# Query and key parts placed by one SBUF-to-SBUF copy instead of a store to HBM and a load, in a two-layer gated attention kernel

### What does this kernel compute?

```python
# x (2, 512, 128), ctx (2, 77, 96)
x = x + tanh(g_xattn[0]) * xattn(layernorm(x), ctx, ...)      # 16 heads of 8, 77 keys
x = x + tanh(g_ffn[0]) * L0_ffn(layernorm(x), ...)            # the part the change touches
x = x + tanh(g_xattn[1]) * xattn(layernorm(x), ctx, ...)
x = x + tanh(g_ffn[1]) * moe(layernorm(x), ...)               # 64 experts, top 8

def L0_ffn(inputs, ew, act_w, We, be, Wq, Wk, Wv, Wo, ln_g, ln_b):
    nodes = {-1: inputs}
    for c in range(6):                                        # 6 nodes, each an attention
        in_q, in_k, in_v = (c - 1, snode, snode + nsrc // 2)  # keys of c = 0..4 from the input
        q = ew[c, 0] * (nodes[in_q] @ We[eq] + be[eq])
        k = ew[c, 1] * (nodes[in_k] @ We[ek] + be[ek])
        v = ew[c, 2] * (nodes[in_v] @ We[ev] + be[ev])
        o = mha(q, k, v, Wq[c], Wk[c], Wv[c], Wo[c])          # 8 heads of 16
        nodes[c] = act_w[c] * o + q
    return layernorm(nodes[5], ln_g, ln_b)
```

### Which lines change?

The two HBM buffers and the steps that store to them (`qw`, `kw`) go. The remaining step (`qr`, `kr`) copies each of the six blocks straight from the tile of parts to 16 partitions of the operand of the scores, one DMA for each block. In the scheduler, the durations of these steps and of the bulk loads are changed, the selection constants `R` follow the last of the `f` loads, and `BY_DVE`, `X_BY_ACT`, `TURNS` and `LIFT` have new values, so that the order on every engine is another.

```diff
-    ('F', 2, 0), ('F', 4, 0), ('F', 2, 1), ('F', 5, 0), ('F', 1, 1), ('X', 0, 0), ('F', 1, 3), ('X', 0, 3), ('F', 0, 2), ('F', 2, 3), ('F', 0, 0),
-    ('X', 0, 1), ('F', 1, 2), ('X', 1, 0), ('F', 0, 3), ('F', 2, 2), ('X', 0, 2), ('F', 1, 0), ('F', 3, 0), ('F', 0, 1),
+    ('F', 3, 0), ('F', 5, 0), ('F', 0, 0), ('F', 2, 0), ('F', 1, 1), ('F', 0, 1), ('X', 0, 0), ('F', 0, 3), ('F', 2, 1), ('X', 1, 0), ('X', 0, 3),
+    ('F', 0, 2), ('F', 2, 3), ('F', 1, 0), ('F', 4, 0), ('F', 1, 2), ('X', 0, 2), ('F', 1, 3), ('X', 0, 1), ('F', 2, 2),
...
-                work[('kw',) + k], work[('kr',) + k] = [('SP', 1.4, 1.4), dma(2.0, 2.8) if w > 128 else dma(.6, 1.4)], [('SP', .4, .4), dma(4.4, 5.3) if w > 128 else dma(1.3, 2.9)]
+                work[('kr',) + k] = [('SP', 1.5, 1.5), dma(3.0, 4.2) if w > 128 else dma(.9, 2.2)]
...
-        work['load_f', c] = [('SP', .9, .9), dma(1.25, 4.6)]
+        work['load_f', c] = [('SP', .9, .9), dma(1.7, 2.2)]
...
-            work['qw', 'F', c, t], work['qr', 'F', c, t] = [('SP', 1.4, 1.4), dma(.6, 1.35)], [('SP', .4, .4), dma(.8, 2.3)]
+            work['qr', 'F', c, t] = [('SP', 1.5, 1.5), dma(.9, 2.2)]
...
-        return [('load_f', a[0] - 1)] if a[0] else []
+        return [('load_f', a[0] - 1)] * bool(a[0])
+    if k == 'load_sel' and a[0] == 'R':
+        return [('load_f', NN - 1)]
...
-                elif k == 'qw':
...
-                    sp.dma_start(to[0:3].rearrange("b p t -> p b t"), QP[n][:, 0:1, :].broadcast_to([P, 3, P])).then_inc(sem_, 16)
-                    W('q_split_Pool', made)
-                    sp.dma_start(to[3:5].rearrange("b p t -> p b t"), QP[n][:, 1:2, :].broadcast_to([P, 2, P])).then_inc(sem_, 16)
-                    sp.dma_start(to[5], QP[n][:, 2, :]).then_inc(sem_, 16)
...
-                    sp.dma_start(qa(c, t)[0:96, :, :].rearrange("p h t -> p (h t)"), qd[slot].rearrange("b (d h) t -> (b d) (h t)", d=16)).then_inc(sems['q_in%d' % slot], 16)
-                elif k == 'kw':
...
+                    W('q_hi_Pool', made)
+                    for part in range(3):
+                        if part == 1:
+                            W('q_split_Pool', made)
+                        for block in (m for m in range(len(QPART)) if QPART[m] == part):
+                            sp.dma_start(qa(c, t)[16 * block:16 * block + 16, :, :], QP[n][:, part, :]).then_inc(sem_, 16)
...
+                    W('k_hi_Pool', made)
+                    for part in range(3):
+                        if part == 1:
+                            W('k_split_Pool', made)
+                        for block in (m for m in range(len(KPART)) if KPART[m] == part):
+                            sp.dma_start(ka(c)[16 * block:16 * block + 16, :, lo:lo + w], KP[:, part, lo:lo + w]).then_inc(sem_, 16)
```

More of the change, by code:

```diff
@@ L66 @@
 SCALED = [c for c in range(NN) if c]
-X_BY_ACT = [(0, 0, 0), (0, 0, 1), (0, 1, 0), (0, 1, 2), (0, 1, 3), (0, 2, 0), (0, 3, 0), (0, 3, 3), (1, 0, 0), (1, 0, 1)]
+X_BY_ACT = [(0, 0, 0), (0, 0, 2), (0, 1, 0), (0, 1, 1), (0, 1, 2), (0, 1, 3), (0, 2, 0), (0, 2, 3), (0, 3, 0), (0, 3, 1), (0, 3, 2), (1, 0, 0), (1, 0, 1)]
 HALVES = [(3, 0), (4, 0), (5, 0)]
@@ L146, in phase @@
         return 'F%d' % s_[2 if s_[0] in ('kx', 'ks') else 1]
-    if s_[0] in ('qw', 'qr') and s_[1] == 'F':
+    if s_[0] == 'qr' and s_[1] == 'F':
         return 'F%d' % s_[2]
@@ L154, in parts_used @@
 def parts_used(kind, c, t):
-    return ('qx', kind, c, t, 1) if (c, t) in FAST else ('qw', kind, c, t)
+    return ('qx', kind, c, t, 1) if (c, t) in FAST else ('qr', kind, c, t)
 def last_of(kind, *step):
@@ L293, in needs @@
         return [node_made(*a), ('prep', a[0]), biases(a[0])]
-    if k in ('qx', 'qw'):
+    if k in ('qx', 'qr'):
         return [query_step(*a[0:3])] + ([('load_sel', 'Q')] if k == 'qx' else []) + ([('qx',) + a[0:3] + (a[3] - 1,)] if k == 'qx' and a[3] else [])
-    if k == 'qr':
-        return [('qw',) + a]
     if k == 's' and a[0] == 'X':
@@ L342, in needs @@
         return [('ks',) + a[0:3], ('load_sel', 'K')] + ([('kx',) + a[0:3] + (0,)] if a[3] else [])
-    if k in ('ks', 'kw'):
-        return [({'ks': 'kb', 'kw': 'ks'}[k],) + a]
+    if k == 'ks':
+        return [('kb',) + a]
     if k == 'kr':
         kind, c, t = a
-        return [('kw',) + a] + [last_of('F', 'st', 'F', *u) for u in UNITS if u[0] == c - NK]
+        return [('ks',) + a] + [last_of('F', 'st', 'F', *u) for u in UNITS if u[0] == c - NK]
     if k == 'vb':
@@ L431 @@
 LOADED = {('ls', 'X0', 0): 3.5, ('ls', 'X0', 1): 6.3, ('ls', 'X0', 2): 6.3, ('ls', 'X0', 3): 6.3, ('kb', 'X', 0, -1): 5.0, ('xT', 'X0', 0): 5.3, ('xv', 0): 8.4, ('tg',): 8.6, ('xb', 0, 0): 7.0,
-          ('load_f', 0): 6.7, ('load_sel', 'K'): 6.7, ('load_sel', 'Q'): 6.7, ('load_sel', 'R'): 6.7, ('bz',): 8.6, ('prep', 0): 14.5, ('prepb', 0): 14.5, ('xv', 1): 17.0, ('kb', 'X', 1, -1): 17.0}
+          ('load_f', 0): 6.7, ('load_sel', 'K'): 6.7, ('load_sel', 'Q'): 6.7, ('bz',): 8.6, ('prep', 0): 14.5, ('prepb', 0): 14.5, ('xv', 1): 17.0, ('kb', 'X', 1, -1): 17.0}
@@ L437 @@
 ]
-UNIT_STEPS = ('qx', 'qw', 'qr', 's', 'mp', 'mT', 'st', 'pv', 'otc', 'otT', 'ctxT')
+UNIT_STEPS = ('qx', 'qr', 's', 'mp', 'mT', 'st', 'pv', 'otc', 'otT', 'ctxT')
 LIFT = {
[12 rows of a table removed]
-    'load_f 1': -37.2, 'load_f 2': 2.5, 'load_f 3': -81.2, 'load_f 4': -13.8, 'load_f 5': -8.6, 'load_moe': -5.5, 'load_moe ': 173.0,
[3 rows of a table removed]
-    'load_sel': -40.9, 'load_sel ': -2.2, 'load_sel K': 12.4, 'load_sel Q': -8.9, 'load_sel R': -2.8, 'load_sel_e': -1.8, 'load_sel_e ': -54.1,
[15 rows of a table removed]
-    'prep F5': 4.8, 'prepB': -51.7, 'prepB ': 30.3, 'prepT': 4.4, 'prepb': 3.7, 'prepb 0': -21.9, 'prepb 5': -15.2, 'prepb F0': -3.7, 'prepb F5': -3.7,
[23 rows of a table removed]
[11 rows of a table added]
+    'load_f': -33.2, 'load_f ': -27.0, 'load_f 0': 23.2, 'load_f 1': -4.4, 'load_f 2': -25.4, 'load_f 3': -2.2, 'load_f 4': 2.6, 'load_f 5': -3.3,
+    'load_moe': -28.5, 'load_moe ': -1.0, 'load_moe 0': 0.4, 'load_moe 1': -15.7, 'load_moe 11': -2.7, 'load_moe 12': -26.9, 'load_moe 13': -0.2,
+    'load_moe 15': 0.3, 'load_moe 16': 0.1, 'load_moe 17': -18.4, 'load_moe 18': -25.3, 'load_moe 19': -31.9, 'load_moe 2': 2.4, 'load_moe 20': -21.8,
+    'load_moe 21': 17.4, 'load_moe 22': 15.0, 'load_moe 23': -15.4, 'load_moe 3': 46.5, 'load_moe 4': -29.5, 'load_moe 5': -8.8, 'load_moe 6': -0.4,
+    'load_moe 7': 5.8, 'load_moe 8': -102.6, 'load_moe 9': 24.4, 'load_sel ': -9.1, 'load_sel K': -21.3, 'load_sel Q': -0.4, 'load_sel_e': -38.8,
[14 rows of a table added]
+    'prep 4': 8.5, 'prep 5': 101.8, 'prep F0': 3.1, 'prep F1': -6.9, 'prep F2': 20.2, 'prep F3': 12.7, 'prep F4': 137.9, 'prepB': 1.2, 'prepB ': -81.3,
[23 rows of a table added]
@@ L684, in q_parts_used @@
             return written(('qx', 'F', c, t, 1)), ('qx', 'F', c, t, 1)
-        return 'q_out%d' % q_slot(c, t), ('qw', 'F', c, t)
-    def k_out(key):
-        return 'k_out%d%d' % (key[1], key[2] + 1)
+        return q_in(c, t)
     def k_in(key):
@@ L723, in signals @@
             own['DVE' if s_ in BY_DVE else 'ACT'] = [(copied(s_[1:])[0], 1)]
-        if k in ('qw', 'qr'):
-            own['SP'] = [('q_out%d' % q_slot(*s_[2:4]), 48) if k == 'qw' else ('q_in%d' % q_slot(*s_[2:4]), 16)]
-        if k in ('kw', 'kr'):
-            own['SP'] = [(k_out(s_[1:]), 48) if k == 'kw' else (k_in(s_[1:]), 16)]
+        if k == 'qr':
+            own['SP'] = [('q_in%d' % q_slot(*s_[2:4]), 16 * len(QPART))]
+        if k == 'kr':
+            own['SP'] = [(k_in(s_[1:]), 16 * len(KPART))]
         if k == 's' and s_[1] == 'X':
@@ L848, in flamingo @@
         sems = {n: ctx.enter_context(nc.semaphore(n)) for n in dict.fromkeys(names)}
-        qd = [nc.dram_tensor(f"q_parts{n}", (6, P, P), bf16, kind="Internal").ap() for n in range(NQF)]
-        kd = nc.dram_tensor("k_parts", (6, P, SQ), bf16, kind="Internal").ap()
         block = ctx.enter_context(nc.Block())
@@ L1207, in emit @@
                         else:
-                            W(k_out(o), ('kw',) + o)
+                            W(k_in(o), ('kr',) + o)
                     W(read(biases(c)), biases(c))
@@ L1745, in emit @@
                         sp.dma_start(WD[:, 4 * j:4 * j + 4, :], moe_down[:, 4 * j:4 * j + 4, :]).then_inc(sems['moe_in'], 16)
-                elif k == 'qw':
-                    _, kind, c, t = s_
-                    n, slot = q_nth[c, t] % 2, q_slot(c, t)
-                    made = ('wq', c, t)
-                    to, sem_ = qd[slot], sems['q_out%d' % slot]
-                    b = q_before(c, t)
-                    if b and b not in FAST:
-                        W(*q_in(*b))
-                    W('q_hi_Pool', made)
-                    sp.dma_start(to[0:3].rearrange("b p t -> p b t"), QP[n][:, 0:1, :].broadcast_to([P, 3, P])).then_inc(sem_, 16)
-                    W('q_split_Pool', made)
```

(28 more changed lines are left out.)

### What did one profiled run look like?

One profiled execution on the slowest core, in us unless ns is written; L12 is line 12 of the kernel. 1 busy time (PEld: TensorE's weight loads), 2 busy tenths in 40 slices (PEclk: granted clock), 3 DMA queues, 4 the chain that ended last, 5 costly groups with the idle time before them and its releaser, 6 DMA issues. The chain is left out here.

```text
span 237.7 us, 7497 instructions; the slowest of 8 cores (230.0 to 237.7 us)
## 1 busy us (share of the span) xinstructions
PE 218.8 (92%) x2828; PEld 176.6 (74%) x2828; DVE 159.5 (67%) x412; ACT 134.1 (56%) x300; POOL 60.7 (26%) x107
## 2 busy tenths in 40 slices
PE   6999499899999999999899997999999889989996
PEld 5787397797888857666587764776877677779995
DVE  4875536678979799799924496999549144256472
ACT  3499733444868652853888474969853606243300
POOL 5610225883602452520711840000000020000000
PEclk9999769999999999999999999999999999999999
DMA  5797911472769758777169358500160000000000
GB/s 88 173 199 118 391 47 30 107 169 65 182 160 275 166 168 183 146 232 211 34 187 239 93 176 209 172 3 0 30 243 3 0 3 0 3 0 3 0 0 15
DMA packets 24979, 26.86 MB, mean 113 GB/s; under 512 B 13248, under 2 KB 19136, under 8 KB 24320
## 3 DMA queue, kind: packets, MB, share of 16 engines
q1 hardware_dynamic: 24832, 26.25, 43.3%
q10 hardware_dynamic: 112, 0.13, 0.2%
HBM read 20.02 MB, written 6.36 MB: 111 GB/s over the span
## 5 line engine op out<-in xcount | busy, mean ns | idle before, releaser
L1283 ACT ACTIVATE pt<-bank 128x512 f32<-128x512 f32 x112 | 57.9, 617 | 6.0 <-PE bank L1016 5.8
L1508 DVE TENSOR_REDUCE nm<-bank 128x1 f32<-128x512 f32 x88 | 55.5, 682 | 2.5 <-PE bank L990 2.3
L1016 PE MATMUL bank<-qaf,kaf 112*128 112x128 bf16 x480 | 33.5, 219 | 1.0 <-issue 0.3
L1016 PEld LDWEIGHTS bank<-qaf,kaf 112*128 112x128 bf16 x480 | 28.6, 97 | 6.3 <-issue 2.8
L1034 PE MATMUL bank<-pt,vf 128*32 128x128 f32 x896 | 30.5, 276 | 0.3 <-ACT pt L1283 0.3
L990 PE MATMUL bank<-kaf,qaf 96*128 96x512 bf16 x88 | 24.8, 380 | 1.9 <-issue 1.4
L1034 PEld LDWEIGHTS bank<-pt,vf 128*32 128x32 f32 x896 | 22.7, 109 | 4.3 <-issue 1.2
L1675 POOL TENSOR_TENSOR rstd<-ve,neghalf 128x1 f32<-128x1 f32 x11 | 6.1, 552 | 67.8 <-DVE ve L1337 54.8
L890 PE MATMUL bank<-q_consts 128*128 128x128 f32 x136 | 21.8, 288 | 0.4 <-DMA q_consts<-in_q_consts 0.4
L1511 DVE TENSOR_REDUCE ft<-bank 128x4 f32<-128x512 f32 x32 | 20.2, 683 | 2.3 <-PE bank L996 2.2
L1536 DVE RECIPROCAL rec<-bank 128x8 f32<-128x8 f32 (+1 forms) x20 | 4.4, 220 | 24.2 <-PE bank L1041 23.7
(11 more groups left out here) (192 smaller groups left out, 409.4 us busy)
## 6 DMA issues: line engine op xcount, KB each, us to landing
kaf<-k_parts SPq DMA_DIRECT2D x5, 768.0 KB, 6.1
edge<-in_f_edges SPq DMA_DIRECT2D x6, 384.0 KB, 14.7
wg<-in_moe_gate SPq DMA_DIRECT2D x8, 256.0 KB, 5.1
wu<-in_moe_up SPq DMA_DIRECT2D x8, 256.0 KB, 5.7
edge<-in_moe_down SPq DMA_DIRECT2D x8, 256.0 KB, 4.6
qaf<-q_parts SPq DMA_DIRECT2D x10, 192.0 KB, 4.3
k_parts<-kp SPq DMA_DIRECT2D x5, 384.0 KB, 3.1
k_parts<-kp SPq DMA_DIRECT2D x5, 256.0 KB, 3.7
```

What stands on the lines that cost most here:

```text
L1016: last = pe.matmul(bank[:, P * r:P * r + P], kk[0:KROWS, h, P * kt:P * kt + P], q[0:KROWS, h, :], start=True, stop=True)
L1283: act.activation(pt(s_)[:, :, :], bank[:, :].rearrange("p (a t) -> p a t", a=4), ACT.Exp, scale=float(DH[kind]) ** -0.5).then_inc(sems['ex ...
L1508: dve.tensor_reduce(m[:, h:h + 1], bank[:], AX.X, ALU.max, negate=True).then_inc(sems[read(s_)], 1)
```

### How long did it take before?

| what | value |
|---|---|
| time, median of 3 runs | 239.82 us (238.7 to 254.63) |
| time of the profiled execution | 239.43 us |
| span of its slowest core (core 0) | 237.7 us |
| spans of the 8 cores | 230.0 to 237.7 us |
| TensorE busy, core 0 | 218.8 us (92%) |
| VectorE, ScalarE, GpSimd busy, core 0 | 159.5, 134.1, 60.7 us |
| TensorE busy from 30 to 40 us, core 1 | 9.18 us |
| TensorE busy from 40 to 50 us, core 1 | 8.54 us |
| DMA, whole span | 26.86 MB; HBM read 20.02 MB, written 6.36 MB |
| mean busy share of the DMA engines, core 0, 70 to 100 us | 0.76 |

### What was expected?

TensorE was taken to bound the kernel, busy for over nine tenths of the span. Of 5.2 us of fillers and idle time about 3 us were expected back: 239.8 - 3 = 236.8 us, range 231.5 to 241.5 us.

### What happened to the run time?

Change in run time: +5.9%.

The changed kernel took 252.17 us (median of 4 runs, 251.36 to 252.99; a fifth took 254.24) against 239.26 us before: a ratio of 1.059, with a 95% interval of 1.048 to 1.071. It is slower by about 13 us. In some runs of these kernels the cores of one die run longer at a lower clock, so the times in this document are medians of all runs, while the ratios compare only the runs without that.

A forecast was written before the change was run, and what follows sets the result against it.

The forecast's parts named there:

- one transfer, six issues instead of four ... I estimate 2 to 3 us: Moving query and key parts within SBUF: one transfer replaces store and load, taking 2 to 3 us, 2 to 4 less per tile.
- nothing sure from the new order elsewhere: Outside the opening's fillers and idle time, the new order of work was counted as no sure gain.
- Most of that is off the path: Most of the 2 to 4 us saved per tile gains nothing, since later steps' keys are made long ahead.
- About 3 us back: TensorE from 30 to 50 us: of at most 5.2 us of fillers and idle time, about 3 us return.
- a steadier opening: Start of the kernel: may avoid part of the slowest core's 7.7 us clock loss; sets the range's low end.
- The way to slower: Opening: TensorE waits behind bulk loads or extra issues and its clock falls, some 7 us more, 246 us; slower by over 2% 0.13.

### Why was the prediction wrong?

**The cause.** The forecast was 236.8 us (231.5 to 241.5) and a small gain; the kernel took 252.17 us, 1.059 of the kernel before. The loss has two causes of about equal size. The first is SyncE's queue. Every move of a tile became six DMA issues in place of four, and an issue of this kind keeps SyncE for some 0.6 us (single ones for 1.7 us) in place of 0.33 to 0.47 us on a free queue. Seven moves of query and key tiles come together, and their 42 issues fill the queue without a gap from 39.5 to 68.1 us. With the block copies alone, and the order of work of before, the kernel before became slower by 2.5%, and TensorE stood still for 4.0 to 5.5 us on every core ahead of the scores (in the slowest core until 54.3 us, some 2.1 us after the last query copy was issued). The second cause is the new order of work. With the same block copies it makes 1.059 of 1.025, that is 3.4% more, and it costs as much when the queue has room: with two copies for each move 1.028 in the new order against 0.980 in the old one. In the new order the first query tile is issued only at 43.3 to 45.3 us, against 31.5 to 35.3 us with the same copies in the old order. From 40 to 70 us TensorE lost 13.4 us of work (core 3 after against core 1 before); about half of it is there with the copies alone.

That it is the number of issues, and not the copying, is shown by changing only that number. With two copies for each move, of as many bytes and rows (made of two of the three parts only, so their values are not those the scores need), the changed kernel took 245.03 us, and its ratio fell from 1.059 to 1.028. The kernel before, with its own way through HBM cut into twelve issues, took 274.83 us, where the kernel before beside it took 239.68 us.

**The step that failed: "one transfer, six issues instead of four ... I estimate 2 to 3 us".** That is the time for one copy to land (2.1 us was measured), and it was taken for the time of the whole move. A move costs the issuing of six, 3.74 us for a query tile, and the landing of the last: some 5.2 us from the first issue to the last landing. For a lone tile this is still shorter than the 2.7 + 4.3 us of before; what is longer is the time on the queue, 3.74 us against 0.38 + 0.38 + 0.47 + 0.33 = 1.6 us, and moves that come together add that up. The sum has no term for it. Set against the scheduler's 1.5 us, the new figure is 2.5 times as long. The Trainium skill, in "DMA: Bandwidth & Descriptors", section "Issuing engines are not separate DMA queues", says that the time a sequencer takes to initiate a DMA is usually small relative to the DMA itself. In this trace it is about a quarter for one copy (0.58 us against 2.1 us to landing); and in a row of copies the landings overlap while the issues do not, so six issues (3.74 us) outlast any one of these copies. In its section "Rules for kernel authors" the same page of the Trainium skill advises making many small transfers into one large one. The runs agree: in the same order of work 2 and 6 issues for each move within SBUF gave ratios of 0.980 and 1.025, and 4 and 12 issues through HBM 1.000 and 1.152.

**The second step that failed: "nothing sure from the new order elsewhere".** The new order of work was put at nothing in the sum, without a row behind it. It measured 3.4% with six issues for each move and 4.8% with two, some 8 and 11 us.

**"Most of that is off the path": wrong in one direction.** That a shorter route gains little on TensorE was right. On an undisturbed core, two copies for each move in the old order gave 230.6 us where the kernel before had 230.0 us. That a longer stay on the queue also costs little was assumed with it, and is false: with six copies for each move in the old order TensorE did 21.7 to 22.6 us of useful work from 40 to 70 us on the eight cores, where it did 25.4 to 28.7 us before, and the clock fell behind the idle time (0.68 from 50 to 60 us on the slowest core).

**"About 3 us back" out of fillers and idle time: not seen.** Fillers are instructions of the program. With two copies in the old order core 1 still ran 2.96 us of them from 30 to 40 us, though the tiles came sooner; only the idle time from 40 to 50 us shrank, from 1.46 to 0.34 us. That kernel did gain 2%, and near where the low end of the range had put it, in the loss of the slower cores: all its cores ran at a clock of 0.999 or more, within 229.4 to 230.6 us, while cores before reached 237.7 us at 0.986. The reason given, a steadier opening, is at most a part: before, cores 3 and 6 stood still for 2.6 and 2.1 us ahead of the scores and had a clock of 0.83 from 50 to 60 us, and with two copies this wait was not there.

**The way to slower was named, but priced too low.** The prediction gave "TensorE waiting in the opening, behind the bulk loads or the 50% more issues on one queue" and 246 us (239.8 + 7 is 246.8), at a chance of 0.13. Both came to pass, and on all cores. In the opening TensorE waits 2.9 to 4.5 us for node 1's weights, and on core 3 the clock over the next 10 us is 0.71. Putting two sets of constants behind the weights of nodes 1 to 3 took this wait away. With two issues for each move that was worth 4.7 us (245.03 to 240.35 us, ratio 1.028 to 1.011); with six issues the ratio fell from 1.059 to 1.044, about as much but at the edge of the noise. The prediction priced one of the two; as far as the ratios show, the two add.

**What is left open.** With two issues for each move and the other load order, the changed kernel is still at 1.011 of before, and the old order with two issues at 0.980. The difference, about 3%, is the rest of the new order, and which part of it costs this was not tried. One trace gives a hint: with both changes, core 1 runs 4.0 us of fillers from 60 to 70 us, where the old order has none. Nor was it tried whether a correct move can be made in fewer than six issues.

### What carries over to other kernels?

Count DMA issues as work of the engine that issues them, and sum them over the stretch in which the tiles are needed together, before counting bytes or latency. A route with fewer bytes that is quicker for one tile loses if it needs more issues on a queue that then runs without a gap. When a planner orders the work, check its cost of a new step against one measured row first: here 1.5 us stood for 3.7 to 4.9 us. And when a change brings a new order of work with it, run the new step in the old order and the new order apart: here each was half of the loss.

### What did the runs show of the hardware?

- The length of an issue hardly depends on what it moves: 0.58 us (median) for a copy of 128 rows into 16 partitions, 0.56 to 0.61 us for one into 48 partitions with three times the rows, and 3.74 us for six copies of 32 KB as for six of 128 KB. Stores of a tile to HBM took 0.38 to 0.47 us on a free queue, and mostly 0.48 to 0.64 us where they followed each other.
- The clock multiplies a wait. With twelve issues for each move TensorE was busy for 4.57 us of the ten from 60 to 70 us, and it got half its clock (0.50) for all of them.
- On an undisturbed core it made almost no difference whether a tile went through HBM in four issues or straight within SBUF in two: 230.0 us against 230.6 us.
